# One VectorE maximum over both score banks of a pair of heads, in place of one for each bank

## The chip, the cores and the metric

The kernel runs on one core of a Trainium2 chip. The metric is the device time of one execution in microseconds (us). An engine's instructions run in the order of its own queue; engines wait for each other through semaphores. TensorE (PE) multiplies matrices from SBUF into PSUM, eight banks of 512 float32 per partition; VectorE (DVE) and ScalarE (ACT) read PSUM; GpSimd (POOL) works in SBUF; SyncE (SP) issues the DMAs.

## What is computed

One decoder layer over 16 sequences of 64 tokens with 256 features: a state-space block with quantised weights, a cross attention, and a gated feed-forward block in 8-bit floats. The change touches only the cross attention, which sees the 1024 tokens as 4 batches of 64 channels by 256 positions, taken in two halves (128 x 256 per tile), and has 8 heads of 8 channels:

```python
q = rope(proj(Wq, bq, x)); k = rope(proj(Wk, bk, c)); v = proj(Wv, bv, c)
p = softmax(q.T @ k / sqrt(8))       # for each head, 256 x 256
out = x + proj(Wo, bo, p @ v)
```

The softmax needs the largest score of each row. The kernel computes the scores once to find these maxima, and then a second time, turned, with the maximum subtracted inside the matmul, so that the exponential can be taken from PSUM and its result is the operand of the product with the values.

## The kernel before

The attention runs over NT = 8 tiles j. A tile has four units u (batch half b = u // 2, group of four heads hg = u % 2), and a unit has two pairs of heads. For each pair TensorE makes two score matmuls of 128 rows by 512 columns (`scores`), one for each half q of the 256 positions: 128 queries against the 256 keys of two heads. Half q goes to PSUM bank q, so pairs use banks 0 and 1 over and over. VectorE takes the maximum over each 256 keys (`maxima` of VectorE), negated, into `mx`; TensorE turns `mx` (`maxima` of TensorE) for the second use of the scores.

Banks 2 to 5 hold the turned scores (`turned`), of which ScalarE takes exponentials; bank 6 the weighted values (`weigh`); bank 7 everything small in turn: projections (`project_qk`, `values`, `output`), transposes (`maxima`, `divide`, `back`). No bank is free.

The order is written out by hand, the same for every tile (`step`): in step j TensorE makes turned scores, weighted values and small products of tile j and j - 1, and between them the score pairs of tile j + 1, eight of them. Steps with `last` below 4 (the last three) leave out the projections of later tiles, and the very last has no scores. The scores of tile 0 stand ahead of the loop, pair behind pair, with two projections between the last ones. VectorE's order follows the same pattern: maxima of tile j + 1, and between them the reciprocal and product of `divide`, the normalisation of a later tile (`stats`, `moments`, `normalise`), the key and query products (`cossin`) and the residual sum.

Semaphores of the scores: each score matmul (L1480) counts `s_full` up by one, and each maximum (L1144) `s_read`. The maximum number n waits for score matmul n; score matmul n waits until maximum n - 2 is done, which is the one that read the same bank last.

The attention is followed by the feed-forward block, which TensorE starts with in its own order.

Of the kernel before, what the change touches and what calls it, by code (L numbers as in the profile page):

```python
# [18 lines left out]
P = 128  # L19
# [4 lines left out]
NT = TOK // P  # L24
# [23 lines left out]
ALU = mybir.AluOpType  # L48
ACT = mybir.ActivationFunctionType
AX = mybir.AxisListType.X  # L50
# [12 lines left out]
def decoder(nc, x, ctx, w_in, w_dt, w_x, w_out, chan, norm_w, att_qk, att_w, att_b, rope, ident, w_gate, w_lin, out):  # L63
# [4 lines left out]
    with ExitStack() as es:  # L68
        def sb(name, shape, dt=F32):
            return es.enter_context(nc.sbuf_tensor(name, shape, dt))  # L70

        def sem(name):
            return es.enter_context(nc.semaphore(name))


        ps = es.enter_context(nc.psum_tensor("ps", [P, 8, 512], F32))
# [61 lines left out]
        qst = [part(0, i) for i in range(2)]  # L138
        kst = part(0, 2)
        qkp = [part(1, i) for i in range(2)]  # L140
        mx = [sb(f"mx{i}", [P, HG, 2, GRP], F16) for i in range(2)]
# [10 lines left out]
        kd = [a.rearrange("p (b h g t) -> p b h g t", b=2, h=HG, g=GRP) for a in (  # L152
            W3[:, 0:2 * HEADS * D].bitcast(F16),
            pp[:].rearrange("p c b t -> p (c b t)")[:, 0:HEADS * D].bitcast(F16))]
# [104 lines left out]
        s_full, s_read = sem("s_full"), sem("s_read")  # L259
# [563 lines left out]
        def _(dve):  # L823
# [314 lines left out]
            def maxima(j, u, pair):  # L1138
                b, hg = u // 2, u % 2
                if hg == 0 and pair == 0 and not (isinstance(j, int) and j < 1):  # L1140
                    dve.wait_ge(mt_full, 2 * (j - 1) + b + 1)
                for q in range(2):
                    dve.wait_ge(s_full, 16 * j + 4 * u + 2 * pair + q + 1)
                    dve.tensor_reduce(mx[b][:, hg, q, 2 * pair:2 * pair + 2],  # L1144
                                      ps[:, q, :].rearrange("p (g k) -> p g k", g=2), AX, ALU.max,
                                      negate=True).then_inc(s_read, 1)

            def divide(j, b):
                dve.wait_ge(nm_full, 2 * j + b + 1)
# [15 lines left out]
            for u in range(4):  # L1165
                maxima(0, u, 0)
                maxima(0, u, 1)
                if u > 1:
                    cossin(3 - u, 2)
# [17 lines left out]
            def step(i, c, last=9):  # L1187
# [4 lines left out]
                def more(u, pair):  # L1192
                    if last > 1:
                        maxima(j + 1, u, pair)
# [90 lines left out]
        def _(pe):  # L1285
# [110 lines left out]
            def take(reader, value):  # L1396
                pe.wait_ge(*bank7[0])
                bank7[0] = (reader, value)
# [71 lines left out]
            def scores(i, c, u, pair):  # L1470

                j, slot, b, hg = 2 * i + c, c % 2, u // 2, u % 2
                if hg == 0 and pair == 0:
                    pe.wait_ge(kd_ok, 8 * j + 4 * b + 4)
                    pe.wait_ge(st_in[slot][b], 16 * 4 * (i + c // 2 + 1))
                for q in range(2):
                    n = 16 * j + 4 * u + 2 * pair + q
                    if not (isinstance(n, int) and n < 2):
                        pe.wait_ge(s_read, n - 1)
                    pe.matmul(ps[:, q, :], qst[slot][:, b, hg, q * P:(q + 1) * P],  # L1480
                              kd[slot][:, b, hg, 2 * pair:2 * pair + 2, :].rearrange("p g t -> p (g t)"),
                              start=True, stop=True).then_inc(s_full, 1)

            def turned(i, c, u, q):

# [26 lines left out]
            def maxima(i, c, b):  # L1512
                j = 2 * i + c
                take(mt_read, 2 * j + b + 1)
                pe.wait_ge(s_read, 16 * j + 8 * b + 8)
                for hg in range(HG):
                    for q in range(2):
                        n = 2 * hg + q
                        last = pe.transpose(ps[0:GRP, 7, n * P // 2:(n + 1) * P // 2].bitcast(F16), mx[b][:, hg, q],
                                            identh[:])  # L1520
                last.then_inc(mt_full, 1)
# [24 lines left out]
            for u in range(4):  # L1546
                scores(0, 0, u, 0)
                if u == 2:
                    maxima(0, 0, 0)
                scores(0, 0, u, 1)  # L1550
                if u > 1:
                    project_qk(3 - u, 0, 2)
# [4 lines left out]
            def step(i, c, last=9):  # L1557
                j = 2 * i + c
                first = isinstance(j, int) and j == 0
                for u in range(4):  # L1560
                    turned(i, c, u, 0)
                    if u == 0 and not first:
                        divide(j - 1, 0)
                    if u == 3 and last > 3:
                        project_qk(0, i, c + 3)
                    if last > 1:
                        scores(i, c + 1, u, 0)
                    turned(i, c, u, 1)
                    if u == 0:
                        maxima(i, c, 1)  # L1570
                    if u == 1 and not first:
                        divide(j - 1, 1)
                    if u == 2 and last > 1:
                        maxima(i, c + 1, 0)
                    if u == 3 and not first:
                        output(j - 1)
                    if u:
                        weigh(i, c, u - 1)
                    elif not first:
                        weigh(i, c - 1, 3)  # L1580
                    if last > 1:
                        scores(i, c + 1, u, 1)
                    if u == 0:
                        values(i, c)
                    if u == 1 and last > 3:
                        project_qk(1, i, c + 3)
                    if u == 2 and not first:
                        back(j - 1)
# [12 lines left out]


            pe.wait_ge(f8_ok, 2)
            pe.wait_ge(s_read, 16 * NT)
            pe.wait_ge(e_ok, 8 * NT)

            def turn_x3(j, c):
# [139 lines left out]
```

## Time and profile before

| | us |
|---|---|
| median of three runs | 340.42 |
| lowest and highest run | 337.49, 343.4 |
| span of the profiled execution | 335.1 |
| VectorE busy | 273.4 |
| TensorE busy | 245.7 |
| ScalarE busy | 171.0 |
| GpSimd busy | 166.7 |

The span reaches from the first instruction of the program that the profiler saw to the last; the runs' times hold also what lies around it. The time of the profiled execution itself was not taken apart from its span. In the rows, a line such as L1144 is a line of the kernel, `ps` is PSUM and `mx` the maxima. Some buffers are used again under their first name: `W`, `pp` and `xpp` in rows of L1480 are the keys and the queries. A matmul's row runs from its start to the modelled end of its results, so rows of matmuls one behind the other overlap.

### The profile page before, as it was taken

What the parts mean: (1) busy time and instruction counts of PE and PEld (TensorE: products, weight loads), DVE (VectorE), ACT (ScalarE), POOL (GpSimd) and SP (SyncE); (2) the same over time, 40 slices, a digit from 0 to 9 for tenths busy, and PEclk for the clock granted to TensorE, in tenths of its full rate; (3) what the DMA queues carried; (4) which work ended last, traced back from release to release, by engine and by line L of the source; (5) the groups of instructions that cost most, each with busy time, mean ns of one, the idle gap of its engine ahead of it and who ended that gap; (6) DMA issues with size and microseconds to landing.
All of it is one profiled execution on the core that took longest, in us unless ns stands there. A gap on an engine that the chain in (4) does not pass through costs nothing. (4 is left out here: it accounts for less than half of the span.)

```text
span 335.1 us, 5886 instructions
## 1 busy us (share of the span) xinstructions
PE 245.7 (73%) x1898; PEld 143.0 (43%) x1898; DVE 273.4 (82%) x507; ACT 171.0 (51%) x256; POOL 166.7 (50%) x208
## 2 busy tenths in 40 slices
PE   0496269285965940207678999999999999997995
PEld 0344224131354420005224555555555545555994
DVE  4798899999989999998897787978797778736564
ACT  1484209735113565131015666666666676695553
POOL 6942834863540274466977656566565666010000
PEclk9999759769897995557779999999999999999999
DMA  7920000009003100000111111111111110000001
GB/s 229 400 100 1 0 2 0 1 5 371 0 2 126 48 0 0 16 0 24 34 52 33 38 52 33 50 30 48 30 50 28 39 36 19 0 3 2 33 32 63
DMA packets 14882, 17.02 MB, mean 51 GB/s; under 512 B 2564, under 2 KB 12812, under 8 KB 14860
## 3 DMA queue, kind: packets, MB, share of 16 engines
q1 hardware_dynamic: 14860, 16.74, 15.3%
q8 instruction: 12, 0.20, 0.2%
q14 instruction: 10, 0.08, 0.1%
HBM read 10.30 MB, written 1.05 MB: 34 GB/s over the span
## 5 line engine op out<-in xcount | busy, mean ns | idle before, releaser
L1144 DVE TENSOR_REDUCE mx<-ps 128x2 f16<-128x512 f32 x128 | 81.9, 684 | 17.9 <-PE ps L1480 17.4
L724 ACT ACTIVATE xc<-ps 128x1024 f32<-128x1024 f32 x64 | 63.9, 1027 | 32.4 <-PE ps L1493 32.0
L1506 PE MATMUL ps<-xc,dtt 128*32 128x256 f32 x512 | 35.1, 384 | 0.1
L1376 PE MATMUL ps<-xq,W 128*128 128x512 bf16 x96 | 23.4, 404 | 12.2 <-issue 9.3
L1414 PE MATMUL ps<-xmw,attqk 128*64 128x256 f32 x64 | 18.6, 417 | 16.8 <-DVE taps L1043 16.6
L1368 PE MATMUL ps<-xpp,taps 128*128 128x512 f32 x48 | 24.5, 668 | 4.1 <-ACT xc L619 4.1
L1480 PE MATMUL ps<-W,xpp 128*128 128x512 f16 x64 | 23.0, 410 | 3.9 <-DVE mx L1144 3.2
L424 POOL TENSOR_TENSOR bb<-da,cc 128x512 f32<-128x512 f32 x8 | 13.4, 1677 | 24.6 <-DVE da L1004 24.6
L502 POOL TENSOR_SCALAR pp<-xpp,quad 128x512 f16<-128x512 f16 x32 | 21.7, 694 | 5.3 <-DMA xpp<-xpp 3.8
L502 POOL TENSOR_SCALAR W<-xpp,quad 128x512 f16<-128x512 f16 x32 | 22.5, 721 | 0.0
L1480 PE MATMUL ps<-pp,xpp 128*128 128x512 f16 x64 | 20.9, 384 | 1.2 <-DVE mx L1144 0.6
L1376 PEld LDWEIGHTS ps<-xq,W 128*128 128x128 bf16 x96 | 9.6, 103 | 25.2 <-issue 12.1
L1506 PEld LDWEIGHTS ps<-xc,dtt 128*32 128x32 f32 x512 | 15.8, 109 | 8.5 <-issue 4.1
L1493 PE MATMUL ps<-xpp,W 128*128 128x256 f16 x128 | 19.2, 273 | 0.0
L479 POOL TENSOR_TENSOR taps<-taps 128x256 f32<-128x256 f32 x16 | 11.7, 730 | 14.4 <-DVE taps L1043 12.9
L1493 PE MATMUL ps<-xpp,pp 128*128 128x256 f16 x128 | 18.8, 273 | 0.0
L452 POOL TENSOR_TENSOR bb<-bb,amb 128x512 f32<-128x512 f32 x8 | 11.3, 1442 | 14.9 <-ACT bb L633 14.9
L1414 PEld LDWEIGHTS ps<-xmw,attqk 128*64 128x64 f32 x64 | 8.0, 146 | 25.1 <-DVE taps L1043 17.1
L1414 PE MATMUL ps<-taps,attqk 128*64 128x256 f32 x64 | 18.6, 417 | 0.0
L491 POOL TENSOR_TENSOR xpp<-taps,xpp 128x256 f16<-128x256 f32 x16 | 10.9, 680 | 15.0 <-ACT xpp L699 15.0
L1368 PEld LDWEIGHTS ps<-xpp,taps 128*128 128x128 f32 x48 | 10.0, 214 | 17.9 <-issue 17.9
L1260 DVE TENSOR_TENSOR uu<-ps,uu 128x1024 fp8e4<-128x1024 f32 x8 | 9.8, 1224 | 9.1 <-ACT uu L796 6.6
(170 smaller groups left out, 593.7 us busy)
## 6 DMA issues: line engine op xcount, KB each, us to landing
xpp<-xpp SPq DMA_DIRECT2D x96, 32.0 KB, 1.9
W<-w_x SPq DMA_DIRECT2D x1, 2048.0 KB, 13.0
W<-w_gate SPq DMA_DIRECT2D x1, 2048.0 KB, 7.4
X<-x_in SPq DMA_DIRECT2D x2, 512.0 KB, 5.0
W<-w_dt SPq DMA_DIRECT2D x1, 1024.0 KB, 8.4
W<-w_lin SPq DMA_DIRECT2D x1, 1024.0 KB, 10.0
X<-ctx_in SPq DMA_DIRECT2D x1, 1024.0 KB, 5.4
taps<-X SPq DMA_DIRECT2D x8, 128.0 KB, 2.0
```

The lines of the kernel that those rows point to most:

```text
L424: pool.tensor_tensor(bb[:, ct], da[:, ct], cc[:, ct], ALU.mult).then_inc(y_ok, 1)
L452: pool.tensor_tensor(dst[:, ct], dst[:, ct], amb[:], ALU.mult).then_inc(done, 1)
L479: pool.tensor_tensor(rot[qk], tqk[qk][:, 0], tqk[qk][:, 1], ALU.add).then_inc(qk_add[qk], 1)
L502: pool.tensor_scalar(kd[c % 2][:, b, :, g, :], kst[:, b], quad[:, g:g + 1], 0.0, ALU.mult, ALU.add).then_inc(kd_ok, 1)
L724: act.activation(pt[2 * (u % 2) + q], ps[:, 2 + 2 * q:4 + 2 * q, :], ACT.Exp).then_inc(e_ok, 1)
L1144: dve.tensor_reduce(mx[b][:, hg, q, 2 * pair:2 * pair + 2], ps[:, q, :].rearrange("p (g k) -> p g k", g=2), AX, ALU.max, negate=True).then ...
L1368: last = pe.matmul(ps[:, CONV[h] + ct % 2, :], taps[:, ct, k], xpp[:, h, ct, :, k:k + T], start=k == 0, stop=k == 3)
L1376: last = pe.matmul(dst, w3(first, k, n, slice(c0 + ct * P, c0 + ct * P + P)), xq[:, h, k, :], start=k == 0, stop=k == CT - 1)
L1414: last = pe.matmul(ps[64 * k:64 * k + 64, bank, r * D:(r + 1) * D], attqk[:, k, qk, r], src, start=True, stop=True)
L1480: pe.matmul(ps[:, q, :], qst[slot][:, b, hg, q * P:(q + 1) * P], kd[slot][:, b, hg, 2 * pair:2 * pair + 2, :].rearrange("p g t -> p (g t)" ...
L1493: last = pe.matmul(ps[:, 2 + g, k * D:(k + 1) * D], kd[slot][:, b, hg, g, k * P:(k + 1) * P], qst[slot][:, b, hg, :], start=True, stop=True)
L1506: last = pe.matmul(ps[32 * g:32 * g + 32, 6, hg * D:(hg + 1) * D], vst[slot][:, b, k, GRP * hg + g, :], pt[2 * (u % 2) + g // 2][:, g % 2, ...
```

## The change

VectorE makes one maximum for both banks of a pair, 1024 elements to four, and counts `s_read` once. TensorE counts `s_full` once for a pair, with the second matmul, and waits ahead of the first matmul of a pair until the maximum of the pair before is done. The two other waits for `s_read` count in pairs.

```diff
             def maxima(j, u, pair):                 # VectorE
...
-                for q in range(2):
-                    dve.wait_ge(s_full, 16 * j + 4 * u + 2 * pair + q + 1)
-                    dve.tensor_reduce(mx[b][:, hg, q, 2 * pair:2 * pair + 2],
-                                      ps[:, q, :].rearrange("p (g k) -> p g k", g=2), AX, ALU.max,
-                                      negate=True).then_inc(s_read, 1)
+                dve.wait_ge(s_full, 8 * j + 2 * u + pair + 1)
+                dve.tensor_reduce(mx[b][:, hg, :, 2 * pair:2 * pair + 2],
+                                  ps[:, 0:2, :].rearrange("p q (g k) -> p q g k", g=2), AX, ALU.max,
+                                  negate=True).then_inc(s_read, 1)
...
             def scores(i, c, u, pair):              # TensorE
...
+                n = 8 * j + 2 * u + pair
+                if not (isinstance(n, int) and n < 1):
+                    pe.wait_ge(s_read, n)
                 for q in range(2):
-                    n = 16 * j + 4 * u + 2 * pair + q
-                    if not (isinstance(n, int) and n < 2):
-                        pe.wait_ge(s_read, n - 1)
-                    pe.matmul(ps[:, q, :], qst[slot][:, b, hg, q * P:(q + 1) * P],
-                              kd[slot][:, b, hg, 2 * pair:2 * pair + 2, :].rearrange("p g t -> p (g t)"),
-                              start=True, stop=True).then_inc(s_full, 1)
+                    last = pe.matmul(ps[:, q, :], qst[slot][:, b, hg, q * P:(q + 1) * P],
+                                     kd[slot][:, b, hg, 2 * pair:2 * pair + 2, :].rearrange("p g t -> p (g t)"),
+                                     start=True, stop=True)
+                last.then_inc(s_full, 1)
...
             def maxima(i, c, b):                    # TensorE
...
-                pe.wait_ge(s_read, 16 * j + 8 * b + 8)
+                pe.wait_ge(s_read, 8 * j + 4 * b + 4)
...
-            pe.wait_ge(s_read, 16 * NT)
+            pe.wait_ge(s_read, 8 * NT)
```

## Rows read from the trace of the kernel before

**Rows 1.** Page, busy us of each engine (share of the span) and instructions.

```profile
PE 245.7 (73%) x1898; PEld 143.0 (43%) x1898; DVE 273.4 (82%) x507; ACT 171.0 (51%) x256; POOL 166.7 (50%) x208
```

**Rows 2.** Groups by line and form, VectorE: busy us, mean ns | idle before, releaser.

```profile
L1144 DVE TENSOR_REDUCE mx<-ps 128x2 f16<-128x512 f32 x128 | 81.9, 684 | 17.9 <-PE ps L1480 17.4
...
L1043 DVE TENSOR_TENSOR taps<-ps,ropet 128x512 f32<-128x512 f32 x16 | 11.0, 689 | 4.8 <-PE ps L1414 4.5
...
L1260 DVE TENSOR_TENSOR uu<-ps,uu 128x1024 fp8e4<-128x1024 f32 x8 | 9.8, 1224 | 9.1 <-ACT uu L796 6.6 <-PE ps L1618 2.4
```

**Rows 3.** Busy time by stretch: its length, each engine, granted clock, DMA.

```profile
165.02:168.43 3.41, 1.96 (x6) 0.49 (x6) 3.41 (x7) 0.00 (x0) 3.41 (x8) 1.00 0.12 31
168.43:171.85 3.42, 3.22 (x11) 0.81 (x11) 2.91 (x5) 0.59 (x1) 3.42 (x10) 0.50 0.18 47
...
208.00:292.00 84.00, 81.31 (x750) 45.48 (x742) 66.36 (x127) 56.46 (x84) 46.50 (x63) 1.00 0.12 34
```

**Rows 4.** Waits, 163 to 293 us: us in total, times, longest.

```profile
PE ps L1480 <- DVE mx L1144: 3.8, 13, 0.9
```

**Rows 5.** Timeline of TensorE, step at 208 us: start, length, [idle before <-releaser].

```profile
208.19 0.61 PE L1480 MATMUL ps<-W,xpp 128*128 128x512 f16 x2
...
209.50 0.85 PE L1480 MATMUL ps<-pp,xpp 128*128 128x512 f16 x2
...
210.99 0.33 PE L1519 MATMUL ps<-identh,mx 128*4 128x128 f16 x3 [0.20 <-DVE cc L1155]
...
212.16 0.60 PE L1480 MATMUL ps<-pp,xpp 128*128 128x512 f16 x2
...
213.49 0.84 PE L1480 MATMUL ps<-pp,xpp 128*128 128x512 f16 x2
...
216.13 0.60 PE L1480 MATMUL ps<-pp,xpp 128*128 128x512 f16 x2
...
218.13 0.59 PE L1480 MATMUL ps<-pp,xpp 128*128 128x512 f16 x2
```

**Rows 6.** Timeline of VectorE, the same step.

```profile
208.62 1.29 DVE L1144 TENSOR_REDUCE mx<-ps 128x2 f16<-128x512 f32 x2 [0.53 <-PE ps L1480]
...
210.56 0.29 DVE L1155 TENSOR_TENSOR cc<-ps,rec 128x128 f32<-128x128 f32 x1
```

**Rows 7.** Timeline of TensorE, steps 5 and 6.

```profile
259.57 0.61 PE L1480 MATMUL ps<-pp,xpp 128*128 128x512 f16 x2
...
260.89 0.84 PE L1480 MATMUL ps<-W,xpp 128*128 128x512 f16 x2
...
286.32 0.61 PE L1480 MATMUL ps<-pp,xpp 128*128 128x512 f16 x2
...
288.10 0.39 PE L1480 MATMUL ps<-pp,xpp 128*128 128x512 f16 x1 [0.21 <-DVE mx L1144]
```

**Rows 8.** Timeline of VectorE, scores of tile 0 ahead of the loop.

```profile
164.69 6.46 DVE L1144 TENSOR_REDUCE mx<-ps 128x2 f16<-128x512 f32 x10
...
176.37 0.69 DVE L1043 TENSOR_TENSOR taps<-ps,ropet 128x512 f32<-128x512 f32 x1 [0.31 <-PE ps L1414]
```

**Rows 9.** Timeline of TensorE, scores of tile 0 ahead of the loop.

```profile
163.73 1.06 PE L1480 MATMUL ps<-W,xpp 128*128 128x512 f16 x2
...
168.42 2.00 PE L1480 MATMUL ps<-W,xpp 128*128 128x512 f16 x3 [0.21 <-DVE mx L1144]
...
177.11 0.38 PE L1554 MATMUL ps<-attb,attw 128*128 128x1 f32 x2 [0.79 <-DVE taps L1043]
```

**Rows 10.** Timeline of TensorE, step 0.

```profile
177.79 0.59 PE L1480 MATMUL ps<-pp,xpp 128*128 128x512 f16 x2
...
179.65 0.39 PE L1480 MATMUL ps<-pp,xpp 128*128 128x512 f16 x1 [0.19 <-DVE mx L1144]
...
180.82 0.69 PE L1480 MATMUL ps<-pp,xpp 128*128 128x512 f16 x2
```

## Prediction

> **What bounds the kernel now.** I read the page first. Its busy times put VectorE ahead at 82% and TensorE at 73% [rows 1], and the largest single group on VectorE is the one that the change touches: 128 maxima of 0.684 us, 81.9 us of work [rows 2]. That looks like a kernel paced by VectorE. So the second view is the busy time by stretch, because a share of the span is a mean over stages [rows 3]. In the attention loop TensorE is busy 81.31 of 84.00 us, VectorE 66.36. There TensorE sets the pace. Only the run of scores ahead of the loop (164.7 to 177 us) is different: from 165.02 to 168.43 VectorE is busy 3.41 of 3.41 us and TensorE 1.96. The third view is who waits for whom [rows 4]: the score matmuls wait 3.8 us in 13 places for a maximum, while the maxima wait 17.4 us for score matmuls [rows 2]. So VectorE has slack in the loop and TensorE has almost none: shortening VectorE's work is worth little there, and a delay of a score matmul is worth its full length.
>
> The fourth view, the timelines, shows why TensorE waits so little. Pairs of score matmuls start at 208.19, 209.50, 212.16, 213.49, 216.13 and 218.13 [rows 5], with other matmuls between them. The two banks work as a double buffer by halves: the first maximum starts 0.43 after its pair (208.62 for 208.19 [rows 6]), while the second matmul runs, and the next pair's first matmul may already start when only the first bank has been read. Only its second matmul waits for the second maximum: the pair at 209.50 takes 0.85 and ends at 210.35, where an unhindered one takes 0.61 [rows 5].
>
> **The change part by part.** Removed: one of two maxima per pair, one increment and one wait; 64 of 128 instructions. Added: nothing but size, the remaining one reads 1024 elements over two adjacent banks. Moved: the maximum waits for the second matmul of its pair, and the first matmul of the next pair waits until both banks have been read.
>
> *The instruction.* No 1024-element maximum is in the trace. Two rows give its size: an addition over one bank takes 0.689, nearly what the maximum takes, and a product over 1024 elements of two banks 1.224 [rows 2]. I take 1.22. Two maxima one behind the other take 1.29 from start to end [rows 6], so a pair saves 0.07, 64 pairs 4.5 us of VectorE. The bounds are 0.68 (two banks for the price of one) and 1.36 (two full durations).
>
> *The handover.* I work it out from rows of the step at 208 us. Before, from the start a of a pair: maxima from a + 0.43 to a + 1.72; the next pair's second matmul starts 0.05 to 0.06 after that (the maxima end at 208.62 + 1.29 = 209.91, the pair ends at 210.35) and takes 0.39 [rows 10]: the earliest end of the next pair is a + 2.17 (208.19 + 2.17 = 210.36; the row says 210.35). After: the pair ends at a + 0.61, the maximum starts 0.04 later (before, a first matmul of 0.39 and a start 0.43 after it), runs 1.22, and after 0.06 the whole next pair runs for 0.61: a + 2.54. Where TensorE has less than that to do between pairs, each turn becomes 0.37 longer. The earliest start of the next pair is a + 1.93. Pairs that are 2.00 or more apart (216.13 to 218.13, 213.49 to 216.13) are not touched; those 1.2 to 1.35 apart are. Nothing else hides them: the matmuls queued behind the waiting one on TensorE (the turned scores, from which ScalarE makes the exponentials, the weighted values) are in one order, and ScalarE, VectorE and GpSimdE wait for these.
>
> It cannot be hidden in the banks either, as each of the two is held until both are read. The Trainium skill asks in Perfetto Trace Analysis, section Optimizing Tensor Performance, that independent matmul groups rotate through different PSUM banks, so that the reading of one overlaps the matmuls of the next; taken for every pair, losing that overlap would cost 64 x 0.37 = 23.7 us, while the rows charge only the pairs that stand closer than 1.93.
>
> *The sum, stage by stage.*
> - Loop steps j = 1 to 4 (17.1 us each): two tight turns. At 208.19 to 209.50 the delay of 0.37 meets a wait of 0.20 that TensorE had anyway behind it, for VectorE's product at 210.56 + 0.29 [rows 5, 6]. That product comes 0.15 later (maximum starts 0.22 later, is 0.07 shorter), so only 0.15 is left. At 212.16 to 213.49 the full 0.37. Together 0.52, four times: 2.1 us.
> - Steps 5 and 6 have no projections of later tiles between their scores: four tight turns each. The first, 259.57 to 260.89 + 0.84, and the last, 286.32 to 288.10 + 0.39, both measure 2.17 [rows 7]; there are eight, so 8 x 0.37 = 3.0 us.
> - Step 7 has no scores, but its first transposes wait for the product behind the last maximum, as above: 0.15.
> - Step 0: the pair at 177.79 leads to one that ends at 180.04 (179.65 + 0.39); after, 177.79 + 2.54 = 180.33. The next ended at 181.51; after, another 1.93 on, 182.26. So 0.75.
> - The run ahead of the loop. Before, ten maxima stand back to back, 6.46 us [rows 8], one pair every 1.2 us, and the double buffer keeps VectorE full. After, each pair costs a full cycle of 0.61 + 0.04 + 1.22 + 0.06 = 1.93. The first pair ends at 163.73 + 1.06 [rows 9], its maximum starts at 164.83, the eighth seven cycles later at 178.34 and ends at 179.56; the key and query product behind it ends about 180.17. Before it ended at 177.06 (176.37 + 0.69 [rows 8]): 3.1 us. TensorE waits for that product at 177.11, so nothing covers it.
> - TensorE's clock in that run. From 168.43 to 171.85 the granted clock is 0.50, the lower of its two levels (1.2 GHz), behind a stretch in which it streamed six score matmuls and no more [rows 3]; three matmuls then take 2.00 us [rows 9]. Before, VectorE's queue covered most of that. After, a pair of 1.06 in place of 0.61 lies in every cycle. With still fewer matmuls in that time I take one such stretch again, two cycles, 2 x 0.45 = 0.9 us. The bounds are 0 and the whole run at the lower level: seven cycles x 0.45 and some more for two projection blocks, about 4.7.
>
> Sum: 2.1 + 3.0 + 0.15 + 0.75 + 3.1 + 0.9 = 10.0 us. The feed-forward stage follows TensorE in order and moves with it. The profiled span is 335.1 us, so 345.1 after. The runs lie 2.4 to 8.3 us above that span (337.49 to 343.4, median 340.42); taken on the median, 350.4.
>
> **The rivals.**
> *VectorE sets the pace after all.* Then a pair saves 0.07, and all 64 save 4.5: 335.9 us. For it speak the 82% [rows 1] and the run at 165 us. Against it, the 17.4 us that the maxima wait for matmuls, and TensorE's 97% (81.31 of 84.00) in the loop. The Trainium skill (VectorE: DVE Perf Modes, Rules for kernel authors) says of chained operations to minimize their count, not their semaphores; by that rule it is this case that should come.
> *Two banks for little more than one* (the one that ends not slower): the turn after is 1.32 plus the instruction, so it loses nothing from 0.85 us down. At 0.68 a tight turn is 2.00 in place of 2.17; fourteen turns give 2.4 and the waits for the product about 1, and the run ahead of the loop loses 7 x 0.19 = 1.3 and the clock 0.9: about 339 us. Against it, both rows of 1024 and 512 elements.
> *The start is hidden*: if step 0 waited for something else than VectorE, the 4.0 us of the run ahead would vanish, leaving 6.0: 346.4 us. For it: GpSimd, which prepares the next keys, is busy all of 165.02 to 168.43 [rows 3]. Against it: TensorE's waits at 177.11 and 179.65 us name VectorE alone [rows 9, 10].
> *The lower clock stays for the whole run*: 4.7 in place of 0.9, 354 us. For it: the scores alone did not keep the higher level [rows 3]. Against it: the projections between the last pairs add work for TensorE, and in the loop the clock is 1.00 [rows 3].
> *It doesn't do what it says*: a maximum as long as two, 1.29 to 1.36, adds 0.07 to 0.14 to some twenty turns: 352 to 353 us.
>
> **How the numbers follow.** Chances: forecast 0.62 (its own range 347 to 353.5), start hidden or shorter handovers 0.16, clock 0.12, two banks for one 0.03, VectorE's pace 0.03, as long as two 0.04. A change of 2% is 6.8 us, about what a measurement of this kernel can tell from none: slower means above 347.2. That is nearly all of the forecast, the clock and the long maximum, 0.72; same 0.26; faster (below 333.6) 0.02. For eight in ten I leave out the two faster cases and the outer part of the clock's: 345 to 355.5.
>
> **What would show it.** The maximum: 64 rows of about 1.22 us. The tight turn: from a pair's start to the next one's end 2.54 in steps 5 and 6, with both matmuls behind the wait, and a wait of score matmuls for the maximum that grows from 3.8 to well over 10 us. The run ahead: pairs 1.9 us apart or more, VectorE no longer full in it, product end at 180 us or later. Untouched: the steps at 216 us, and the length of the feed-forward stage. The forecast is wrong if the maximum is well under 1 us, if the first matmul of a pair doesn't wait, or if step 0 starts when it did.

## The result and the profile after

| | before | after |
|---|---|---|
| median of the runs made side by side, us | 341.75 (337.49 to 343.4) | 349.97 (349.76 to 351.98) |
| ratio, with its 95% interval | | 1.0338 [1.03, 1.0376] |
| span of the profiled execution, us | 335.1 | 348.3 |
| first score matmul at, us | 163.73 | 165.20 |
| from there to the product at line 1554 ("ahead") | 13.38 | 18.75 |
| from there to the start of the last pair of score matmuls ("loop") | 113.18 | 119.46 |
| from there to the end ("tail") | 44.84 | 44.89 |

The kernel became slower by about 3%; 350.4 us was forecast. The medians hold all runs; the ratios, here and below, compare the runs of the faster of two states alone (before 337.49 and 340.42, mean 338.96; after all four, mean 350.42). The table cuts the span at three places that both traces have. The 1.47 us by which the attention started later are no part of the change: nothing ahead of it was touched, and over the kernels run here the first score matmul stands anywhere from 163.7 to 169.8 us. What belongs to the change is 5.37 us ahead of the loop and 6.28 in it, 11.7 in all, where the sum forecast 10.0. All kernels below are compared by these stages too, since that takes the different starts out.

The loop repeats to about 0.1 us where it is untouched. The part ahead does so less: with two maxima it measured 13.38, 12.73, 14.18 and 14.23 us in the four kernels that leave it as it was, with the merged one and its turns as here 18.75, 18.68, 18.75 and 18.75, so its loss lies between 4.5 and 6.0 us. This spread goes with TensorE's granted clock. From 2 us behind the first score matmul on, the clock was at its lower level for 3.4, 0, 6.8 and 6.8 us of the part ahead in the four kernels with two maxima, in the order of their times above, and for 10.2 us in the four with the merged one. Busy time by stretch of the second and third of the four, which are the kernels of experiments 12 and 6 (columns as in [rows 3]):

```profile
166.65:178.00 11.35, 7.77 (x37) 2.71 (x38) 10.39 (x17) 1.00 (x2) 8.58 (x19) 1.00 0.17 47
...
171.18:178.00 6.82, 6.19 (x20) 1.72 (x19) 5.32 (x9) 0.59 (x1) 3.80 (x8) 0.50 0.19 55
```

The page of the kernel after, the busy times and the group of the maximum (columns as in [rows 1] and [rows 2]):

```profile
PE 245.0 (70%) x1894; PEld 141.6 (41%) x1898; DVE 269.8 (77%) x443; ACT 171.8 (49%) x256; POOL 166.7 (48%) x208
...
L1143 DVE TENSOR_REDUCE mx<-ps 128x4 f16<-128x1024 f32 x64 | 78.3, 1224 | 35.2 <-PE ps L1479 35.1
```

64 instructions of 1.224 us stand in place of 128 of 0.684 [rows 2]. VectorE has 64 instructions and 3.6 us of work less than in [rows 1], and the kernel takes longer. The change did what it says; what it saved was time on an engine that was waiting. That the maxima wait 35.1 us for score matmuls, 17.4 before [rows 2], says the same from VectorE's side.

Who waits for whom, 165 to 306 us of the kernel after (us in total, times, longest):

```profile
DVE mx L1143 <- PE ps L1479: 35.1, 54, 1.2
...
PE ps L1479 <- DVE mx L1143: 16.6, 23, 1.4
```

The second line is the one that answers to [rows 4]: the waits of score matmuls for a maximum grew from 3.8 us in 13 places to 16.6 in 23. These waits are longer by 12.8 us, near the 11.7 that the stages lost.

Busy time by stretch after (columns as in [rows 3]):

```profile
167.00:170.40 3.40, 1.21 (x4) 0.23 (x4) 2.00 (x3) 0.00 (x0) 3.40 (x12) 1.00 0.20 52
170.40:180.64 10.24, 6.47 (x20) 1.60 (x20) 5.83 (x6) 0.59 (x1) 3.31 (x5) 0.50 0.12 35
217.00:302.00 85.00, 76.90 (x710) 43.05 (x708) 60.58 (x82) 55.20 (x81) 46.20 (x63) 1.00 0.12 33
```

In the loop TensorE is now busy 76.90 of 85.00 us, where it was 81.31 of 84.00 [rows 3], and VectorE 60.58: neither is full, they wait for each other in turn. Ahead of the loop the granted clock is 0.50, the lower level of 1.2 GHz, for 10.24 us, behind a stretch in which TensorE was busy 1.21 of 3.40 us. Before it was one stretch of 3.42 us [rows 3].

The timeline of TensorE after (columns as in [rows 5]), first the scores of tile 0, then a step of the loop, then step 6:

```profile
165.20 1.06 PE L1479 MATMUL ps<-W,xpp 128*128 128x512 f16 x2
...
167.58 0.60 PE L1479 MATMUL ps<-W,xpp 128*128 128x512 f16 x2 [1.32 <-DVE mx L1143]
...
169.50 0.60 PE L1479 MATMUL ps<-W,xpp 128*128 128x512 f16 x2 [1.32 <-DVE mx L1143]
...
171.43 1.04 PE L1479 MATMUL ps<-W,xpp 128*128 128x512 f16 x2 [1.32 <-DVE mx L1143]
173.87 1.01 PE L1479 MATMUL ps<-W,xpp 128*128 128x512 f16 x2 [1.41 <-DVE mx L1143]
...
176.21 1.03 PE L1479 MATMUL ps<-W,xpp 128*128 128x512 f16 x2 [0.80 <-DVE mx L1143]
...
179.08 1.03 PE L1479 MATMUL ps<-W,xpp 128*128 128x512 f16 x2
181.43 0.61 PE L1479 MATMUL ps<-W,xpp 128*128 128x512 f16 x2 [1.32 <-DVE mx L1143]
...
183.95 0.38 PE L1554 MATMUL ps<-attb,attw 128*128 128x1 f32 x2 [0.90 <-DVE taps L1043]
...
216.42 0.60 PE L1479 MATMUL ps<-W,xpp 128*128 128x512 f16 x2
...
218.43 0.59 PE L1479 MATMUL ps<-pp,xpp 128*128 128x512 f16 x2 [0.53 <-DVE mx L1143]
...
286.43 0.61 PE L1479 MATMUL ps<-W,xpp 128*128 128x512 f16 x2
...
288.45 0.59 PE L1479 MATMUL ps<-pp,xpp 128*128 128x512 f16 x2 [0.54 <-DVE mx L1143]
...
290.59 0.61 PE L1479 MATMUL ps<-pp,xpp 128*128 128x512 f16 x2
...
292.51 0.61 PE L1479 MATMUL ps<-pp,xpp 128*128 128x512 f16 x2 [0.44 <-DVE mx L1143]
```

Read the starts of the pairs. At the higher clock the cycle is 167.58, 169.50, 171.43: 1.93 us each, the forecast figure. Behind the pairs that take 1.01 to 1.06 the cycle is 2.34 to 2.44, once 2.87. In step 6 a tight turn, from a pair's start to the next one's end, measures 292.51 + 0.61 - 290.59 = 2.53, where 2.54 was forecast and 2.17 stood before [rows 7]; and one, 288.45 + 0.59 - 286.43, measures 2.61. Every tight turn now shows both matmuls of its pair in one entry behind the wait; before, the wait stood ahead of the second matmul alone [rows 7].

The timeline of VectorE after, the maximum of a tight turn with what releases it:

```profile
287.08 1.23 DVE L1143 TENSOR_REDUCE mx<-ps 128x4 f16<-128x1024 f32 x1 [0.80 <-PE ps L1479]
```

The pair that it reads ended at 286.43 + 0.61 = 287.04; the maximum starts 0.04 behind that and ends at 288.30 or 288.31. The next pair starts at 288.45, 0.15 later; in the turn of 2.53 it starts 0.06 later. That tenth of a microsecond is a point of its own below.

### The profile page after: what moved, and what is told of

Its sections match the earlier page's. It is cut to its first block and busy times, and to the rows that moved or that the text cites. A ratio compares the mean times of both kernels' runs of the same rounds, so it can differ in the third digit from the quotient of the medians.

```text
span 348.3 us, 5742 instructions
## 1 busy us (share of the span) xinstructions
PE 245.0 (70%) x1894; PEld 141.6 (41%) x1898; DVE 269.8 (77%) x443; ACT 171.8 (49%) x256; POOL 166.7 (48%) x208
## 5 line engine op out<-in xcount | busy, mean ns | idle before, releaser
L1143 DVE TENSOR_REDUCE mx<-ps 128x4 f16<-128x1024 f32 x64 | 78.3, 1224 | 35.2 <-PE ps L1479 35.1
L724 ACT ACTIVATE xc<-ps 128x1024 f32<-128x1024 f32 x64 | 64.5, 1024 | 36.7 <-PE ps L1493 36.1
L1506 PE MATMUL ps<-xc,dtt 128*32 128x256 f32 x512 | 35.1, 384 | 0.1
L1375 PE MATMUL ps<-xq,W 128*128 128x512 bf16 x93 | 24.4, 423 | 12.8 <-issue 9.3
L1413 PE MATMUL ps<-xmw,attqk 128*64 128x256 f32 x64 | 19.9, 440 | 16.5 <-DVE taps L1043 16.4
L1479 PE MATMUL ps<-W,xpp 128*128 128x512 f16 x64 | 21.4, 420 | 12.0 <-DVE mx L1143 11.0
L1479 PE MATMUL ps<-pp,xpp 128*128 128x512 f16 x64 | 19.3, 382 | 5.6 <-DVE mx L1143 5.6
L479 POOL TENSOR_TENSOR taps<-taps 128x256 f32<-128x256 f32 x16 | 11.7, 730 | 23.5 <-DVE taps L1043 21.1
L1413 PE MATMUL ps<-taps,attqk 128*64 128x256 f32 x64 | 19.9, 440 | 0.0
```

Source lines behind the costliest of these rows:

```text
L479: pool.tensor_tensor(rot[qk], tqk[qk][:, 0], tqk[qk][:, 1], ALU.add).then_inc(qk_add[qk], 1)
L724: act.activation(pt[2 * (u % 2) + q], ps[:, 2 + 2 * q:4 + 2 * q, :], ACT.Exp).then_inc(e_ok, 1)
L1143: dve.tensor_reduce(mx[b][:, hg, :, 2 * pair:2 * pair + 2], ps[:, 0:2, :].rearrange("p q (g k) -> p q g k", g=2), AX, ALU.max, negate=True ...
L1375: last = pe.matmul(dst, w3(first, k, n, slice(c0 + ct * P, c0 + ct * P + P)), xq[:, h, k, :], start=k == 0, stop=k == CT - 1)
L1413: last = pe.matmul(ps[64 * k:64 * k + 64, bank, r * D:(r + 1) * D], attqk[:, k, qk, r], src, start=True, stop=True)
L1479: last = pe.matmul(ps[:, q, :], qst[slot][:, b, hg, q * P:(q + 1) * P], kd[slot][:, b, hg, 2 * pair:2 * pair + 2, :].rearrange("p g t -> p ...
```

## The experiments

The theories, as the expectations name them. **A**: the loss comes from the handover of the pair, the start that waits for the second matmul and the release that waits for the whole read; each half of it costs 0.21 to 0.22 per tight turn, and the long instruction itself saves 0.07. **B**: the long instruction costs, however the handover is made. **C**: the turns of 2.61 are those ahead of which the pair has three waits (keys, queries, maximum read), and the order of the waits matters. The letters from D on are explained in the expectations.

**1. The late start alone.** The kernel before, each first maximum waiting for both matmuls:

```
-  dve.wait_ge(s_full, 16 * j + 4 * u + 2 * pair + q + 1)
+  dve.wait_ge(s_full, 16 * j + 4 * u + 2 * pair + 2)
```

> Two maxima of 512 as before, released bank by bank as before, but the first one waits for both matmuls of its pair. Theory A (the handover by whole pairs is the loss, one half of it the later start): in a tight turn the maxima lie 0.22 us later, so from a pair's start to the next one's end 2.38 us in place of 2.17; the tile ahead of the loop turns every 1.78 us in place of 1.20, 7 x 0.58 = 4.1 us; the loop 3 to 4 us longer. Theory B (the long instruction over two banks is itself the loss, by holding both banks and meeting TensorE's writes): short maxima, so all as before, turn 2.17, span about that of before.

Measured 345.69 us; ahead 17.22, loop 117.13. TensorE's timeline of this kernel, step 6:

```profile
290.83 0.61 PE L1480 MATMUL ps<-pp,xpp 128*128 128x512 f16 x2
...
292.31 0.90 PE L1480 MATMUL ps<-pp,xpp 128*128 128x512 f16 x2 [0.44 <-DVE mx L1144]
```

The turn is 292.31 + 0.90 - 290.83 = 2.38, 0.21 over before. The 0.90 show that the second matmul still waits for its own bank.

**2. The late release alone.** The kernel before, the first matmul of a pair waiting until both banks are read:

```
-  if not (isinstance(n, int) and n < 2):
-      pe.wait_ge(s_read, n - 1)
+  if q == 0 and not (isinstance(n, int) and n < 2):
+      pe.wait_ge(s_read, n)
```

> Two maxima of 512, started bank by bank as before, but the first matmul of a pair waits until both banks of the pair before have been read. Theory A (the other half of the loss is the later release): tight turn 0.43 + 1.29 + 0.06 + 0.61 = 2.39 us in place of 2.17; ahead of the loop again 1.78 us for a pair, 4.1 us; in the loop about 3 us, less than with the late start, since the later matmul at the step's beginning falls into a wait that TensorE has there anyway. Theory B (the long instruction): as before, turn 2.17.

Measured 352.64 us; ahead 18.56, loop 117.73; the attention started at 169.81, 6.1 later than before, so the time itself says little here. TensorE's timeline, step 6:

```profile
301.92 0.61 PE L1480 MATMUL ps<-pp,xpp 128*128 128x512 f16 x2
...
303.69 0.60 PE L1480 MATMUL ps<-pp,xpp 128*128 128x512 f16 x2 [0.42 <-DVE mx L1144]
```

Again 2.37 (303.69 + 0.60 - 301.92), 0.20 over before. In this kernel the low clock reached into the loop, as the busy time by stretch shows (columns as in [rows 3]):

```profile
174.70:191.80 17.10, 12.83 (x46) 4.56 (x46) 10.56 (x19) 2.33 (x4) 7.19 (x15) 0.50 0.08 24
```

From the product at line 1554 to the last score pair of step 0 it took 15.49 us, 13.87 in the kernel before. So up to 1.6 us in the 117.73 of its loop can go with the clock and not with the release.

**3. Both, still with two maxima.** The two edits above together:

> Both at once, with two maxima of 512: the change without its longer instruction. Theory A: the halves add, tight turn 0.61 + 0.04 + 1.29 + 0.06 + 0.61 = 2.61 us, 0.07 more than the change; ahead of the loop a pair every 2.00 us (5.6 us more than before), the loop about 7 us more; in all 12 to 13 us over before, at or a little above the change's 350 us. Theory B: 341 us, the time of before.

Measured 355.95 us, ratio 1.0493 [1.0376, 1.0609]; ahead 19.22, loop 120.65. TensorE's timeline, step 6:

```profile
301.51 0.60 PE L1480 MATMUL ps<-pp,xpp 128*128 128x512 f16 x2
...
303.50 0.60 PE L1480 MATMUL ps<-pp,xpp 128*128 128x512 f16 x2 [0.65 <-DVE mx L1144]
```

The turn is 2.59 to 2.60: 2.17 + 0.21 + 0.21. The halves add. By stages the kernel loses 5.84 + 7.47 = 13.3 us, where 12 to 13 were expected; the ratio's interval, 12.7 to 20.6 us on 337.86, has this at its lower end. With 128 short maxima the stages are longer than with 64 long ones, whose turn is 2.53. So the long instruction gains its 0.07 per turn, and the handover that it forces costs 0.43. A holds and B falls.

**4. The order of the waits.** The kernel after, with the wait for the maxima put ahead of those for keys and queries:

```
-  if hg == 0 and pair == 0:
-      pe.wait_ge(kd_ok, 8 * j + 4 * b + 4)
-      pe.wait_ge(st_in[slot][b], 16 * 4 * (i + c // 2 + 1))
   n = 8 * j + 2 * u + pair
   ...
       pe.wait_ge(s_read, n)
+  if hg == 0 and pair == 0:
+      pe.wait_ge(kd_ok, 8 * j + 4 * b + 4)
+      pe.wait_ge(st_in[slot][b], 16 * 4 * (i + c // 2 + 1))
```

> The changed kernel; where a score pair has three waits ahead of its first matmul (the first pair of a batch half: keys, queries, maxima read), the one for the maxima comes first and not last. In the changed kernel these turns measure 2.61 us and the others 2.53. Theory C (the 0.08 us lie in the handling of several waits behind each other): the 2.61 become 2.53 or the other way a little more, some 15 turns, about 1 us in all. Theory D (they lie in what VectorE does there, the product and statistics behind the maximum): unchanged 2.61.

Measured 349.75 us; ahead 18.68, loop 119.30. TensorE's timeline, a step of the loop and step 6:

```profile
216.20 0.61 PE L1479 MATMUL ps<-W,xpp 128*128 128x512 f16 x2
...
218.31 0.59 PE L1479 MATMUL ps<-pp,xpp 128*128 128x512 f16 x2 [0.63 <-DVE mx L1143]
...
286.21 0.60 PE L1479 MATMUL ps<-W,xpp 128*128 128x512 f16 x2
...
288.13 0.61 PE L1479 MATMUL ps<-pp,xpp 128*128 128x512 f16 x2 [0.44 <-DVE mx L1143]
```

In step 6 the turn of 2.61 became 2.53: half of C holds, and D falls. In steps 1 to 4, which run as a loop over the tile and whose waits compare with a register, the same turn (216.42 to 219.02 in the kernel after, 2.60) became 2.70: now two waits stand behind the one that comes last. The time does not move, as gain and loss nearly cancel; about 1 us had been expected. The Trainium skill (Perfetto Trace Analysis, section Identifying Dependency Chains) says that an instruction that waits for several engines may get semaphore instructions of its own put ahead of it. The trace of the kernel after agrees: TensorE's queue has 15 of them on line 1477, 0.051 us each, as many as there are pairs with waits for keys, queries and a maximum.

**5 and 6. Where the loss lies.** The kernel before, with the merged maximum for tile 0 alone (ahead of the loop and nowhere else), and for tiles 1 to 7 alone (the same lines under the opposite condition); TensorE's waits stay by halves, and the merged maximum counts s_read by two:

```
+  if isinstance(j, int) and j == 0:
+      dve.wait_ge(s_full, 16 * j + 4 * u + 2 * pair + 2)
+      dve.tensor_reduce(mx[b][:, hg, :, 2 * pair:2 * pair + 2],
+                        ps[:, 0:2, :].rearrange("p q (g k) -> p q g k", g=2), AX, ALU.max,
+                        negate=True).then_inc(s_read, 2)
+      return
```

> One maximum for both banks only for the eight pairs of tile 0, ahead of the loop; tiles 1 to 7 as before. Theory A (each stage pays for its own tight turns): from the first score matmul to the bias product about 18.7 us in place of 13.4 (of the changed kernel: 18.75), the loop as before, 113.2; in all about 5.4 us over before. Theory E (part of what is lost ahead is given back later, since the loop had slack): loop shorter than 113.2, total less than 3 us over before.

> One maximum for both banks only for tiles 1 to 7; tile 0 as before. Theory A: the stretch ahead as before, 13.4 us, the loop about 119.4 in place of 113.2, total 6.3 us over before; with the run that merges only ahead of the loop it adds up to the change's 11.7. Theory E (the stages lean on each other): sum of both clearly under or over the change's.

Tile 0 alone: 343.78 us, ratio 1.0156 [1.0085, 1.0227]; ahead 19.24, loop 113.19, that of before to 0.01. Tiles 1 to 7 alone: 347.11 us, ratio 1.0208 [1.0128, 1.0288]; ahead 14.18, loop 120.61. So each stage pays for its own turns, and nothing is given back later: E falls. The two losses, 19.24 - 13.38 = 5.9 and 120.61 - 113.18 = 7.4, add to 13.3 where the change has 11.7. VectorE's timeline of the second of them shows why:

```profile
284.59 1.23 DVE L1144 TENSOR_REDUCE mx<-ps 128x4 f16<-128x1024 f32 x1 [0.79 <-PE ps L1486]
```

The pair that it reads started at 283.87 and ended 0.61 later, at 284.48: the maximum starts 0.11 behind the matmul, 0.04 in the kernel after, and the turns are 2.60 and 2.68. Over some 24 tight turns, those of tile 0 included, 0.07 each make 1.7 us, which closes the sum.

**7. What those 0.07 are.** Three things differ from the kernel after: every matmul counts s_full (G), s_read is counted by two (H), and TensorE waits by halves. The kernel after with the first of these put back:

```
-  dve.wait_ge(s_full, 8 * j + 2 * u + pair + 1)
+  dve.wait_ge(s_full, 16 * j + 4 * u + 2 * pair + 2)
...
-                   start=True, stop=True)
-  last.then_inc(s_full, 1)
+                   start=True, stop=True).then_inc(s_full, 1)
```

> The changed kernel, but each of the two score matmuls counts the semaphore up, and the maximum waits for the second count. In the two runs that merge in one stage alone the turns measured 2.60 us and not 2.53, and there both semaphores count differently from the changed kernel. Theory G (the count by each matmul makes the maximum start 0.11 us behind the second matmul in place of 0.04): turns of 2.60 and 2.68 us in steps 5 and 6, loop about 120.6 us in place of 119.5. Theory H (the count by two of the other semaphore does it): turns 2.53 and 2.61, loop 119.5.

Measured 349.8 us; ahead 18.75, loop 119.45, turns 2.53 and 2.61: the same as the kernel after in every stage, so G falls. TensorE waits by halves in experiment 1 too, and there a maximum starts at 291.48, 0.04 behind the end of its pair (290.83 + 0.61). H is left, and the traces show what it does. The semaphore instructions on VectorE's queue at the line of the wait for s_full, first in the kernel with tiles 1 to 7 merged, then in the kernel after (line, queue, count, ns, first and last start):

```profile
L1143 DVEq EVENT_SEMAPHORE  x56: 21/21/50, 181.8 to 301.8; - x56
...
L1142 DVEq EVENT_SEMAPHORE  x6: 21/21/49, 185.3 to 297.6; - x6
```

In the traces these hold a wait and touch no data. Where the maximum counts by two, each of the 56 has its wait in one of them, ahead of it; where it counts by one, 58 of the 64 maxima carry the wait themselves. A count by two in a kernel that is otherwise the kernel after was not run.

**8. Merged where the next pair is far.** If the loss is in the tight turns, the merge must be free elsewhere. The kernel before with the merged maximum at the 37 of 64 pairs whose next pair starts 1.9 us later or more, none of them in tile 0 (the merged branch is that of 5 and 6):

```
+  if (u, pair) in LOOSE[...]:
+  LOOSE = [[], [(1, 0), (1, 1), (2, 0), (2, 1), (3, 0)],
+           [(0, 0), (1, 0), (1, 1), (2, 0), (2, 1), (3, 0)],
+           [(0, 0), (1, 0), (2, 0), (3, 0)]]
```

> One maximum for both banks wherever the next pair stands at least 1.9 us behind (5 of 8 pairs in tile 1, 6 of 8 in tiles 2 to 5, 4 of 8 in tiles 6 and 7; 37 of 64), two maxima with the handover by banks at all tight turns and ahead of the loop. Theory A: nothing is lost and, as VectorE has slack in the loop, nothing gained: loop 113.2 us within 0.5, tight turns 2.17, total within 0.5% of before. Theory B (the long instruction over two banks is itself the loss): 37 of 64 of the change's loss or nearly so, 5 to 6 us over before. Theory F (VectorE's time counts after all): 37 x 0.07 = 2.6 us under before.

Measured 340.33 us beside 340.34 for before, ratio 1.0051 [1.0019, 1.0082]; ahead 14.23, where nothing is merged; loop 113.31. The page, the groups of the maxima:

```profile
L1144 DVE TENSOR_REDUCE mx<-ps 128x4 f16<-128x1024 f32 x37 | 45.3, 1223 | 12.9 <-PE ps L1486 12.7
L1150 DVE TENSOR_REDUCE mx<-ps 128x2 f16<-128x512 f32 x54 | 34.6, 686 | 8.7 <-PE ps L1486 8.5
```

37 long maxima of the same 1.223 us, and the loop is as long as before to 0.13 us, so the half per cent of the ratio is not lost there; the tight turns stay at 2.16 to 2.17. Well over half of the change costs almost nothing, and it gains nothing either, though it takes 37 instructions from VectorE. The length of the instruction is not the loss, and the count of VectorE's instructions is no gain: B and F fall.

**9. Four banks ahead of the loop.** The kernel after, where the pairs of tile 0 take banks 0 and 1 and banks 4 and 5 in turn (4 and 5 hold nothing else there once the projections ahead have been read):

```
+  lo = 4 * pair if isinstance(j, int) and j == 0 else 0
...
-                    ps[:, 0:2, :]...
+                    ps[:, lo:lo + 2, :]...
...
+  elif n > 1:
+      pe.wait_ge(s_read, n - 1)
...
-      last = pe.matmul(ps[:, q, :], ...
+      last = pe.matmul(ps[:, lo + q, :], ...
```

> The changed kernel; the scores of tile 0, ahead of the loop, use banks 0 and 1 and banks 4 and 5 in turn (4 and 5 are free there), so a pair may start while the one before is read. Theory A (the loss ahead of the loop is the missing second buffer): VectorE is full again, a pair every 1.14 to 1.2 us; from the first score matmul to the bias product 13 to 13.5 us in place of 18.75, the loop unchanged at 119.4; in all about 5.5 us under the changed kernel, 344 us. Theory B (the long instruction): no gain, 18.7 us, 350 us.

Measured 344.35 us, ratio to before 1.0192 [1.0127, 1.0258]; ahead 12.53, loop 119.45. TensorE's timeline:

```profile
167.20 0.60 PE L1486 MATMUL ps<-W,xpp 128*128 128x512 f16 x2 [0.62 <-DVE mx L1144]
168.33 0.60 PE L1486 MATMUL ps<-W,xpp 128*128 128x512 f16 x2 [0.53 <-DVE mx L1144]
...
177.35 0.38 PE L1563 MATMUL ps<-attb,attw 128*128 128x1 f32 x2 [1.67 <-DVE taps L1043]
```

With a second pair of banks these two pairs stand 1.13 us apart in place of 1.93, and 18.75 - 12.53 = 6.2 us return, of which part is the clock's (its low stretch lasted 3.4 us in place of 10.2): the part ahead is then shorter than in any of the four kernels with two maxima there. The rule on rotating matmul groups through PSUM banks (the Trainium skill, Perfetto Trace Analysis, section Optimizing Tensor Performance) agrees with this row: two banks read as one are no rotation, two pairs of banks are.

**10. Work for TensorE ahead of the loop.** How much of the 5.4 us ahead is the clock? The kernel after with two more score matmuls behind most pairs of tile 0, written into bank 4, which nobody reads: additional work, nothing is left out.

```
...
+  for q in range(2):
+      pe.matmul(ps[:, 4, :], qst[slot][:, b, hg, q * P:(q + 1) * P],
+                kd[slot][:, b, hg, 2 * pair:2 * pair + 2, :]..., start=True, stop=True)
```

> The changed kernel; ahead of the loop two more score matmuls into bank 4, which nobody reads, follow each of the first six pairs but the last two projections' ones, so that TensorE is busier while VectorE reads. It tells what part of the 5.4 us lost ahead of the loop is the clock. Theory C1 (the lower granted clock costs about 2 us there): granted clock 1.00 after 170 us, pairs 1.93 us apart throughout, stretch ahead 16.5 to 17 us. Theory C2 (the clock doesn't matter since VectorE sets the cycle): stretch stays at 18.7 us, whatever the clock.

Measured 348.37 us; ahead 17.29, loop 119.41. Busy time by stretch (columns as in [rows 3]):

```profile
170.00:173.40 3.40, 1.54 (x7) 0.43 (x6) 2.39 (x2) 0.00 (x0) 2.86 (x6) 0.99 0.19 49
173.40:176.80 3.40, 3.40 (x12) 1.03 (x12) 1.47 (x2) 0.59 (x1) 0.00 (x0) 0.50 0.08 21
176.80:182.00 5.20, 3.53 (x22) 1.19 (x18) 4.44 (x5) 0.42 (x1) 2.12 (x3) 1.00 0.08 26
```

With more work the low clock lasted 3.4 us in place of 10.2, and the part ahead is 1.46 us shorter although TensorE does more. That is between the two expectations. If the added matmuls cost something themselves, the clock is worth more than this 1.5 of the 5.4 us; no run with the merged maximum and two banks holds the higher level to the end of this part.

**11 and 12. TensorE's order evened.** If closeness of pairs is the price, an order with more even pairs should return it. In both kernels the second half of the turned scores goes ahead of the first score pair (in units 0 and 1, in steps 5 and 6 in all units), and the maxima's transposes behind the weighted values:

```
+  early = last > 1 and (u < 2 or last < 4)
+  if early:
+      turned(i, c, u, 1)
...
-  turned(i, c, u, 1)
-  if u == 0:
+  if not early:
+      turned(i, c, u, 1)
+  if u == 0 and (first or not early):
...
+  if u == 0 and not first and early:
+      maxima(i, c, 1)
```

> The changed kernel with TensorE's order evened out: in the units whose score pairs stand close, the second half of the turned scores goes ahead of the first score pair, and the transposes of the maxima behind the weighted values. Same work. Theory A (a pair costs only where the next one stands closer than 1.93 us): the two close turns of steps 1 to 4 grow to 1.76 us of other work, those of steps 5 and 6 to 1.7 to 1.8; the loop falls from 119.5 to 113 to 115 us, most of the loop's loss is gone with the long maximum in place; total 344 to 345 us. Theory B (the long instruction itself costs): loop stays within 1 us of 119.5.

> The kernel before with the same evened order. Theory A: with the handover by banks a turn costs nothing from 1.55 us on; no turn in the loop is closer any more, TensorE's 3 us of waits for maxima and about 1 us of waits for the product in the loop go: loop 109 to 111 us in place of 113.2, total 2 to 4 us under before. Against it: ScalarE gets its work in twos and may become late; then the loop stays at 113 us or grows.

On the kernel after: 346.5 to 352.98 us in four runs, 350.83 in the profiled one, whose attention started at 169.81; the 344 to 345 us that were expected did not come. Ahead 18.75, loop 115.56: 3.9 of the 6.3 us returned (113 to 115 had been expected). Steps 1 to 4 are within 0.1 of before (17.27 and 17.18 us a step for 17.20 and 17.09). Steps 5 and 6 keep 15.78 for 15.35 before: eight cycles of 1.93 are 15.4 us, more than the 14.41 that these steps take with the maxima by halves (below), so no order of TensorE's work hides them.

On the kernel before: 336.05 us, ratio 0.9899 [0.9857, 0.9941]; ahead 12.73, loop 110.36, and steps 5 and 6 take 14.41. It is faster than the kernel before by 1%. Its busy time by stretch:

```profile
200.00:284.00 84.00, 83.10 (x771) 47.12 (x773) 67.91 (x129) 57.02 (x85) 51.23 (x70) 1.00 0.13 37
```

TensorE is busy 83.10 of 84.00 us, 81.31 before [rows 3], with the maxima by halves: here the double buffer has what it needs, and the loop is TensorE's own work.

## Why the prediction was right, and which of its terms were off

The direction and the mechanism came out as forecast, and the change of the time to within 1.7 us (10.0 for 11.7 by stages). That the time itself is met to 0.4 us (350.4 for 349.97) is luck: two misses cancel. The span was forecast as 345.1 and is 348.3: 1.7 of the 3.2 us between them are the undersized sum, 1.5 the later start of the attention. And the forecast put the time 5.3 us above the span, the distance of the median before from a faster profiled execution, while every run lies 1.7 to 1.9 us above its own span (350.18 for 348.3). Point by point:

- *The maximum*, 1.22 us from a product of the same size: 1.224. A neighbour in the trace with the same elements and the same source gave the price of an instruction that the trace did not have. VectorE's work fell by 3.6 us where 4.5 had been forecast: 81.9 and 78.3 us over 64 pairs are 1.28 and 1.22, a saving of 0.06 a pair and not of 0.07.
- *The handover*, 2.54 per tight turn and 1.93 per cycle: 2.53 and 1.93. Experiments 1 to 3 confirm its parts: 0.21 for the start, 0.21 for the release, 0.07 back.
- *Steps 1 to 4*, 2.1 us: 2.2 (17.20 and 17.09, from last pair to last pair, became 17.74 and 17.64). The first tight turn of a step did meet TensorE's wait for VectorE's product and left little of itself.
- *Steps 5 and 6*, 3.0 us: 3.25 (15.35 became 16.98 each). The count of eight turns was right. Two in each step measure 2.61 and not 2.54, those with three waits ahead of them: 4 x 0.07 = 0.3.
- *Step 0*, 0.75 us: 0.86 (from the product at line 1554 to its last pair 13.87 became 14.73). *Step 7 and behind*, 0.15: the tail grew by 0.05.
- *The run ahead of the loop*, 3.1 + 0.9 = 4.0 us: 5.37. The cycles at the higher clock are as forecast. The term that was mis-sized is the clock: "one such stretch again, two cycles, 2 x 0.45 = 0.9" became four cycles, which exceed 1.93 by 0.51 + 0.41 + 0.94 + 0.42 = 2.28 us (2.44, 2.34, 2.87 and 2.35 in the timeline). In the one of 2.87 no wait for VectorE is named: a projection block, for tile 2, runs there at the lower clock, and the next pair stands behind it on TensorE. The forecast named a whole run at the lower level as a bound, but counted a stretch of the length that stood in the trace of before. In experiment 10, where the low stretch was shorter, 1.5 of it came back.

Added up: 2.2 + 3.25 + 0.05 + 0.86 + 5.37 = 11.7, where 10.0 stood; 1.4 of the 1.7 that were missing stand in the part ahead, behind the low clock; that this part varies by up to 1.5 us without any change, as its low stretch is shorter or longer, leaves the size of this one term open by as much. The medians are 8.2 us apart, less than the stages lost; by the ratio it is 0.0338 x 338.96 = 11.5.

The rivals. That VectorE sets the pace fell with the first page: less work on it, more time. So did, for this merge, the rule to minimize the count of chained operations (the Trainium skill, VectorE: DVE Perf Modes, section Rules for kernel authors): 64 instructions and 3.6 us fewer, ratio 1.0338, and in experiment 8 37 fewer for no gain. The measurement decides against carrying it over to these two operations, which read nothing of each other's and were the two halves of a double buffer. Two banks for the price of one and a maximum as long as two fell with 1.224. That the start is hidden fell with the merge in tile 0 alone (experiments 5 and 6), which paid 5.9 us ahead of the loop and kept the loop at 113.19. The lower clock for the whole run did not come, but it was nearer than its chance of 0.12 suggests: 10.2 us of the run, and in experiment 1 the clock was low from the start of this part, at 164.58, to 177.3 us, 12.7 of its 17.2 us.

## What to carry to other kernels

Two evacuations of two banks by one instruction save 0.06 to 0.07 us and turn a double buffer into a single one: the read starts one matmul later (0.21) and the bank comes free one matmul later (0.21). Price it by the spacing of the producer's turns: free where the producer comes back later than pair, read and handovers take (here 1.93 us), the whole sum where it comes back sooner. Merge, then, where another pair of banks takes the double buffer's place (experiment 9: 12.53 us ahead, where two maxima took 12.73 or more), or leave the halves and even out the producer's order, which gave 1% here (experiment 12).

## What the runs showed of the hardware that was not expected

- The start of a score matmul behind a maximum depends on how many waits stand ahead of it and in which order: 0.06 us behind the end of the maximum with one, 0.15 with three, and with the last wait moved to the front 2.53 in place of 2.61 per turn where the values are constants, but 2.70 in place of 2.60 in the loop, where they come from a register.
- In the kernels where the maximum counts s_read by two it started 0.11 us behind its matmul, 0.04 where it counts by one: 0.07 in every tight turn (experiments 5 to 7). In their traces the wait for s_full stands in a semaphore instruction of its own ahead of each such maximum, 56 for 56 with tiles 1 to 7 merged.
- A lower clock that comes in a sparse stretch can outlast it: in experiment 2 the granted clock was 0.50 from 174.7 to 191.8 us, past the product at 188.38 and into step 0, with TensorE busy 12.83 of 17.10.
- The part ahead of the attention, the same in all kernels, put the first score matmul anywhere from 163.7 to 169.8 us, a difference of half the effect under study, which only a cut of the trace into stages takes out. And the same part ahead of the loop, with two maxima, had the lower clock for 0, 3.4 or 6.8 us in different kernels, and took 12.73, 13.38 or about 14.2 us.
